# Row scatters issued in twos with a wait for each landing, and the first layer's experts three attention rows later

### What does this kernel compute?

```python
xn = _layernorm(x, axis=-1)
x = x + _L0_attn_ref(xn, ...) + _L0_ffn_ref(xn, ...)   # top 1 of 8 experts, capacity 512, one 128x128 matrix each
xn = _layernorm(x, axis=-1)
x = x + _L1_attn_ref(xn, ...) + _L1_ffn_ref(xn, ...)   # top 2 of 8 experts, 128 -> 256 -> 128
...
# layer 0: tokens go to expert slots and come back weighted
exp_in = jnp.einsum('tec,th->ech', dispatch, xt)
exp_out = jnp.einsum('ech,efh->ecf', exp_in, W) + b[:, None, :]
out = jnp.einsum('tec,ecf->tf', combine, exp_out)
```

### What does the change do?

POOL no longer paces its scatters by attention rows and transforms. It issues two, waits until both have landed, and issues the next two. Layer 0 is one series of 32, and layer 1 four series of 16, each with a semaphore of its own. The first layer's experts are put into the attention rows 11 to 18 in place of 8 to 15.

```diff
-MOE0_FROM = 8
+MOE0_FROM = 11
...
-            def behind_attention(i):
-                r = i // 4
-                if i % 4 == 0:
-                    pool.wait_ge(s_full, r + 2)
-                if i % 4 == 1:
-                    pool.wait_ge(pt_full, pt_full_at(r, r % J // 4))
-                if i % 4 == 2 and r:
-                    pool.wait_ge(o_full, r)
-
-            def behind_transforms(i):
-                if 16 <= i < 48:
-                    pool.wait_ge(x_full, (i - 16) // 2 + 1)
-                if i >= 48 and i % 2 == 0:
-                    pool.wait_ge(b_full, (i - 48) // 2 + 5)
-
-            def scatter_rows(dst, slots, bound, done, pace, at, tiles=range(NT)):
-                for i in tiles:
-                    pace(at + i)
+            def scatter_rows(dst, slots, bound, done, tiles=range(NT)):
+                for k, i in enumerate(tiles):
+                    if k and k % 2 == 0:
+                        pool.wait_ge(done, 16 * k)
                     pool.indirect_dma_start(dst[:, :], bass.IndirectOffsetOnAxis(ap=slots[:, i:i + 1], axis=0),
                                             row[:, i, :], None, bounds_check=bound,
                                             oob_is_err=False).then_inc(done, 16)
...
-            scatter_rows(slots0, slot0, SLOTS0 - 1, sent0, behind_attention, 0)
+            scatter_rows(slots0, slot0, SLOTS0 - 1, sent0)
...
             for h in range(2):
-                scatter_rows(slots1, slot1, SLOTS1 - 1, sent1[h], behind_transforms, 0, range(h * NT // 2, (h + 1) * NT // 2))
+                scatter_rows(slots1, slot1, SLOTS1 - 1, sent1[h], range(h * NT // 2, (h + 1) * NT // 2))
...
-                scatter_rows(slots1, slot2, SLOTS1 - 1, sent1[2 + h], behind_transforms, NT, range(h * NT // 2, (h + 1) * NT // 2))
+                scatter_rows(slots1, slot2, SLOTS1 - 1, sent1[2 + h], range(h * NT // 2, (h + 1) * NT // 2))
```

### What did one profiled run look like?

The page is one execution under the profiler, slowest core; times in us unless marked ns, Lnnn a source line. Parts: engine busy times, 40 slices in busy tenths (PEclk is TensorE's granted clock), DMA queues, the critical chain, the costliest instruction groups (busy, mean ns, idle before and its releaser), DMA issues.

```text
span 510.2 us, 8123 instructions
## 1 busy us (share of the span) xinstructions
PE 362.4 (71%) x2228; PEld 295.3 (58%) x2228; DVE 303.7 (60%) x807; ACT 199.5 (39%) x501; POOL 290.2 (57%) x283
## 2 busy tenths in 40 slices
PE   2483689913999958799598589930499989999400
PEld 0371355912769526579487468830388889888400
DVE  3968579210676756363598999300148877885274
ACT  1472042410434315562222001220168866886270
POOL 2756008773576476710139777777237775777452
PEclk9999699975999979888879969985599989999955
DMA  9999992713331211100000125311313322332094
GB/s 243 406 200 164 165 203 62 211 51 77 89 104 44 78 42 41 43 0 1 1 6 17 41 70 153 93 47 52 81 44 90 100 78 78 90 97 73 17 365 121
DMA packets 63305, 50.27 MB, mean 99 GB/s; under 512 B 7314, under 2 KB 58200, under 8 KB 63006
## 3 DMA queue, kind: packets, MB, share of 16 engines
q1 hardware_dynamic: 56704, 36.92, 31.0%
q0 software_dynamic: 6400, 12.50, 7.4%
q10 hardware_dynamic: 158, 0.33, 0.3%
HBM read 26.18 MB, written 24.22 MB: 99 GB/s over the span
## 4 chain that ended last, share of the span: by engine, by line
PE 30%; DVE 12%; issue 6%; POOL 5%; DMA 3%; ACT 2%; DVEq 1%; SPq 0%; ACTq 0%; POOLq 0%
PE psS L1070 16%; PE psO L1070 10%; POOL slots L753 4%; PE psT L1339 2%; DMA work<-moe 1%; DVE xres L1773 1%; PE psS L1320 1%; PE psT L1070 1%; DVE hT L1741 1%; ACT row L951 1%; PE psT L1174 1%; ACT work L934 1%; DVE ys L1701 0%; DVEq L1747 0%; DMA slots<-row,slot 0%
## 5 line engine op out<-in xcount | busy, mean ns | idle before, releaser
L753 POOL DMA_INDIRECT slots<-row,slot x96 | 110.7, 1153 | 73.7 <-issue 52.4
L762 POOL DMA_INDIRECT moe<-ys,xs x64 | 65.1, 1017 | 50.8 <-DVE ys L1751 22.9
L1070 PE MATMUL psS<-work 128*128 128x512 f32 (+3 forms) x96 | 41.5, 546 | 17.4 <-DVE work L1550 8.8
L1070 PE MATMUL psO<-w12r,hT 128*128 128x128 f32 x288 | 47.4, 288 | 5.5 <-DVE hT L1741 5.1
L1025 ACT ACTIVATE w12r<-w 128x514 f32 x72 | 45.6, 633 | 13.8 <-PE psO L1070 10.6
L1741 DVE TENSOR_SCALAR hT<-psS,w12r 128x128 f32<-128x128 f32 x72 | 21.7, 343 | 46.2 <-PE psS L1070 46.1
L1070 PE MATMUL psS<-xsT,w12r 128*128 128x128 f32 x288 | 48.5, 292 | 0.5 <-ACT xsT L1032 0.4
L1557 DVE TENSOR_REDUCE work<-psS 128x1 f32<-128x128 f32 (+7 forms) x32 | 24.1, 752 | 32.8 <-PE psS L1070 31.1
L1070 PEld LDWEIGHTS psO<-w12r,hT 128*128 128x128 f32 x288 | 38.7, 195 | 8.2 <-issue 7.4
L944 ACT ACTIVATE work<-psT 128x512 f32<-128x512 f32 (+3 forms) x32 | 16.5, 516 | 67.7 <-PE psT L1174 67.7
L1070 PEld LDWEIGHTS psS<-xsT,w12r 128*128 128x128 f32 x288 | 39.1, 197 | 4.5 <-ACT xsT L1032 2.0
(11 more groups left out here) (285 smaller groups left out, 844.0 us busy)
## 6 DMA issues: line engine op xcount, KB each, us to landing
slots<-xs SPq DMA_DIRECT2D x13, 516.0 KB, 14.2
xs<-slots SPq DMA_DIRECT2D x64, 64.5 KB, 2.0
work<-moe SPq DMA_DIRECT2D x8, 512.0 KB, 3.9
xres<-in_x SPq DMA_DIRECT2D x4, 512.0 KB, 9.4
mats<-in_fw SPq DMA_DIRECT2D x1, 2048.0 KB, 11.0
moe<-xs SPq DMA_DIRECT2D x4, 512.0 KB, 8.3
mats<-in_iv SPq DMA_DIRECT2D x8, 256.0 KB, 3.0
xT<-moe SPq DMA_DIRECT2D x4, 512.0 KB, 8.3
```

The costliest lines, as they stand in the source:

```text
L753: pool.indirect_dma_start(dst[:, :], bass.IndirectOffsetOnAxis(ap=slots[:, i:i + 1], axis=0), row[:, i, :], None, bounds_check=bound, oob_ ...
L762: pool.indirect_dma_start(dst[:, :], bass.IndirectOffsetOnAxis(ap=row_slots[l][m][:, D:ROWW].bitcast(I32), axis=0), ys[:, n % UNROLL, :], ...
L1070: return pe.matmul(o, lhsT, rhs, start=start, stop=stop)
```

### How long did it take before?

| what | us |
| --- | --- |
| time, median of 3 runs | 509.38 (508.43 to 509.99) |
| the profiled execution, its own time | 512.42 |
| its span | 510.2 |
| PE busy | 362.4 (71%) |
| DVE busy | 303.7 (60%) |
| POOL busy | 290.2 (57%) |
| ACT busy | 199.5 (39%) |

### Did it help?

The kernel now needs 17.9% more time.

The changed kernel takes 600.75 us (median of 10 runs, 597.27 to 606.78) beside 509.68 us of the kernel before on the same chip: a ratio of 1.1786, 95% interval 1.1745 to 1.1828. It is slower by 91 us. Its profiled execution took 606.03 us with a span of 603.9 us, 93.7 us more than before; both profiles are of executions some us above the medians (606.03 and 512.42 us), so that stage lengths read from them are those of single executions.

The account below looks back on a forecast made before the run. The prediction took POOL's scatters to bound both layers where the change acts. It summed 509.4 us before, 29 us for layer 0's waits, 53 us for layer 1's and 2 us for the later experts to near 593 us, between 572 and 604.

Parts of the forecast that it names:

- Both layers' scatters are on the path: Layers 0 and 1: POOL's scatters bound both, so every microsecond a series gets longer moves all that follows.
- The price of a pair: POOL's scatter loop: a pair costs 4.4 to 4.5 us in place of about 2.55 us, 1.9 us more per wait.
- The restart of 0.78 us: On POOL, within each pair's price: 0.78 us from a release to the next start.
- the sum would have been 558 us: Cheaper case for POOL's waits: restart without the 0.78 us, 1.1 us for each wait, 558 us in all.
- the 29 and 53 us forecast: Added scatter time: about 29 us for 15 waits in layer 0, 53 us for 28 waits in layer 1.
- the later experts: Layer 0: the first expert's output stands behind a row with a projection at low idle clock, adding 2 us.
- The attention rows 8 to 10: Layer 0: TensorE does these rows inside its idle time, which takes nothing from the end.
- The strongest way to no loss: Both layers: fast landings make waits free, moved rows save some 7 us, 502 us; chances 0.01 faster, 0.01 the same.

### Why was the prediction right, and where a term was off?

The main cause is that POOL, by waiting for both scatters of a pair before it issues the next, puts one DMA round trip and its own restart into every pair, on a stretch that bounds the program in both layers. With the waits alone (the experts left at row 8) the kernel took 590.31 us beside 506.27 us of the kernel before on the same chip, 84 us of loss. With the waits taken out of the changed kernel it took 515.86 us. The changed kernel as it is takes 600.75 us, beside 509.68 us before.

- **Both layers' scatters are on the path.** The prediction had it that each microsecond of a series moves all that follows. Shown: in the changed kernel the stretch from the first scatter to the load of the expert rows grew from 44.4 to 75.4 us in layer 0 and from 99.2 to 158.0 us in layer 1, together 89.8 of the 93.7 us between the two spans. With the waits left in layer 1 alone the one run took 561.95 us, where the changed kernel took 600.75 us on another chip, so what layer 0 loses is not absorbed before layer 1 starts.
- **The price of a pair.** Forecast were 4.4 to 4.5 us in place of 2.55 us: a step of 1.27 us, a landing of 2.3 to 2.5 us, and 0.78 us until POOL starts again. An undisturbed pair took 4.38 us (1.28, 2.31 and 0.79 us), and POOL idled 2.37 us on average in the 43 waits in place of 0.30 us. The restart of 0.78 us, read in the kernel before from DVE's result to POOL's send, held for a landing too; without it the sum would have been 558 us.
- **What the wait costs is exposure, not the wait.** With each pair waiting for the pair before the last, 38 waits were left and the kernel took 516.6 us, 0.7 us from the kernel without any: the release mostly came before POOL was due, and the gap stayed at 0.30 us. Only late landings showed, mainly in layer 0, whose scatters were 5 us longer in the profile than without waits. The prediction did not treat this separately; its sum would have been the same.
- **Both layers cost somewhat more than the 29 and 53 us forecast.** Layer 0 grew by 31.0 us, with one wait of 5.54 us among its 15. Layer 1 grew by 58.8 us in the changed kernel, and by 54.5 and 54.1 us in the kernels with the experts at row 8 and with waits in layer 1 alone. The undisturbed pairs fit the forecast. The rest lies in pairs during the convolution's forward part whose issue or landing took longer, such as one wait of 4.53 us. What held them was not tried.
- **The step that was mis-sized is the later experts.** The prediction gave them 2 us, for a first output behind a projection at low clock. They cost about 7 us, by the ratios 1.1786 with them at row 11 and 1.1648 at row 8; the intervals of the two ratios leave room for 3 to 11 us. The first send-back started 15.8 us behind the load in place of 9.4 us, since the row in front of the first expert's product now began with a projection, eight matmuls of 512 columns, which the row there before did not have. They took 5.92 us after a long idle, at a granted clock of 0.64 on average; at 1.00 the same group took 3.60 us before. So the low clock makes 2.3 us, about what the prediction added, and the projection itself the 3.6 us that it left out. With the waits taken out, and only 4.25 us of idle in front, the group still took 4.94 us and the send-back started 14.8 us behind the load. The attention rows 8 to 10 did move into the idle time, as the prediction said, and brought the end nothing: TensorE, ahead with its rows, then waited 13.05 us for DVE in place of 5.66 us, and DVE had itself waited 12.69 us for the first of POOL's sums of the experts' results into the residual, in place of 5.29 us.
- **The strongest way to no loss** was that landings would come so fast with two in flight that the waits are free. They did not: with two in flight the median landing was 2.4 us in layer 0 and the shortest 2.2 us, next to 2.5 and 2.3 us over all scatters before.

The sum of 593 us was 8 us below the measured time and within its range. Against the two profiles, 84 us were forecast and the span grew by 93.7 us: layer 0's scatters by 31.0 us (29 forecast), layer 1's by 58.8 us (53), and the way to the first send-back by 6.4 us (2), while the stretch from there to layer 1's first scatter became 2.3 us shorter. The likely cause is the clock, as far as these profiles can tell. In this stretch the six kernels profiled (before, changed, and four variants of the changed one) took 130.2 to 136.9 us without regard to waits or experts, and both ends of this range are kernels with the experts at row 11, which run the same code in this stretch. The windows view of the end of attention, from the changed kernel (start:end us, span, then PE, PEld, DVE, ACT and POOL busy, PEclk, DMA share, GB/s):

```profile
264.00:272.00 8.00, 6.56 (x59) 6.15 (x56) 2.76 (x10) 4.30 (x10) 0.00 (x0) 1.00 0.01 2
272.00:279.00 7.00, 7.00 (x64) 6.86 (x64) 2.41 (x14) 1.48 (x3) 1.36 (x3) 1.00 0.00 0
```

and from the changed kernel with its waits taken out:

```profile
226.00:236.00 10.00, 8.90 (x56) 8.69 (x54) 2.23 (x7) 3.98 (x9) 0.00 (x0) 0.71 0.01 2
236.00:246.60 10.60, 10.26 (x73) 9.83 (x73) 3.92 (x18) 2.35 (x5) 1.25 (x3) 0.79 0.00 0
```

Much the same matmuls run at a granted clock of 1.00 in the one (2.4 GHz) and of 0.71 and 0.79 in the other, parts of which are then at 1.2 GHz. The kernel before had 1.00 and then 0.81 there. What set the clock was not tried. One kernel can differ so from run to run: without waits it took 509.67 us at a granted clock of 0.886 on average over the run, and 515.39 to 517.16 us in three runs at 0.870 to 0.874. So the spread of this stage, 6.7 us, is as large as the cost put down to the later experts, and a difference of 1% between two of these kernels can't be put down to their code without looking at this stage.

### What carries over to other kernels?

Before a wait is put between DMAs, add up one period of the loop: the issue of what is left, the landing of the last, and the restart of the issuing engine, here 1.28 + 2.31 + 0.79 us for two scatters which took 2.55 us without such waits. If a limit on what is in flight is wanted, wait for the group before the last, on a semaphore of its own for every other group: here that kept at most four scatters of a series in flight, and took 516.6 us where no wait at all took 515.9 us. Moving work into an engine's idle time gained nothing here, where the end hung on another engine's series. And work that others wait for should not be put behind a long group, least of all on the low clock that was seen behind an idle.

### What did the runs show that was not expected?

A landing is not a constant. In layer 0 the changed kernel has one pair whose wait is 5.54 us in place of 2.1 to 2.3 us. From its timeline of POOL:

```profile
87.67 0.97 POOL L739 DMA_INDIRECT slots<-row,slot  x1 [2.17 <-DMA slots<-row,slot]
88.95 0.97 POOL L739 DMA_INDIRECT slots<-row,slot  x1 [0.30 <-issue]
95.46 0.97 POOL L739 DMA_INDIRECT slots<-row,slot  x1 [5.54 <-DMA slots<-row,slot]
```

The longest landing of layer 0 took 6.0 us, from the issue at 88.95. The DMA view of the window from 84 to 100 us, in 40 slices of 0.4 us (busy share of the 16 engines in tenths):

```profile
DMA  0040040000559799999999999999999693031002
```

The engines were busy nine tenths and more from about 90 to 96 us, with loads of the second layer's weights, the largest of 1024 KB. With the experts at row 8 the same place shows a wait of 5.03 us. With the waits lagging by a pair, the same place still shows a wait of 4.28 us, and layer 0's scatters took 47.6 us in place of 42.5 us. That the weight loads hold the landing was read from these views, not tried. The Trainium skill says, under "DMA: Bandwidth & Descriptors", in the section "Anatomy of one DMA — SWDGE (gpsimd) path", that a DMA's fixed cost of about 2 us is mostly the receipt from the target memory, which the semaphore's update has to wait for. The undisturbed landings of 2.3 us agree with that size; the landing of 6.0 us, with the DMA engines busy, does not.

One scatter in layer 1, issued as DVE began the convolution's forward part, kept POOL for 12.30 us before the change and 12.29 us after it, in place of 0.97 us. It is the second scatter of the layer in every kernel here, at 12.29 to 12.30 us each time. The waits neither made nor cured it.
